# Residual and outputs by rows in a graph layer with a mixture of experts: no turning of x2, and four waits at other places

## The chip, the cores and the metric

The kernel runs on one core of one Trainium2 chip. A core has five engines that work side by side and meet at semaphores: TensorE (PE; its weight loads are shown apart as PEld), VectorE (DVE), ScalarE (ACT), GpSimd (POOL) and SyncE (SP), which here only issues transfers between main memory (DRAM) and the on-chip memory (SBUF). TensorE writes to PSUM, eight banks of 128 x 512 floats. The metric is device microseconds from the first to the last instruction, as the median of the runs.

## The reference

`x` is 4096 x 128, `adj` a 4096 x 4096 matrix of weights. Everything is float32.

```
# layer 1: graph layer on the ball
h    = mobius_matvec(W, layernorm(x)); h = mobius_add(h, expmap0(bias))
s    = adj @ logmap0(h)                       # 4096 x 4096 @ 4096 x 128
x2   = x + expmap0(relu(logmap0(expmap0(s)))) # with projections: a gain for each row
# layer 2: a network with 16 experts, an expert for each group of 64 rows
h    = relu(layernorm(x2) @ Wi.T + bi)        # 256 wide
for l in 0, 1:
    h = relu(h @ Ws[l].T + bs[l] + h @ Wr[l, e].T + br[l, e] + h)   # e: the group's expert
out  = x2 + h @ Wo.T + bo
```

What is computed is the same before and after the change. `x2` is needed twice: normalised and turned (features on the partitions) as the input of layer 2, and once more as the residual that is added to the outputs.

## The kernel before, in words

All numbers of lines are those of the kernel before.

The graph product is tiled into 8 blocks of 512 rows of the result (`BLOCKS`, `ROWS`). A block is a sum over 32 tiles of 128 columns of `adj` (`KT`), in 8 chunks `c` of 4 tiles. In block 0 all tiles are single float32 products (L1283). In blocks 1 to 7 the first 28 tiles are products of split values: ScalarE rounds the unit to `adj_hi` (L566), VectorE makes the rest `adj_lo` (L996), and TensorE sums three products (L1295 to L1297); the last 4 tiles (L1274) are again single float32 products. `adj` comes in units of 512 KB through a ring of seven, issued by SP (L402); SP waits until VectorE has made `adj_lo` of the unit that held the place before.

Each engine has one queue that it runs in order; the order is written out by hand, and positions in it are given by the chunk at which a step stands (constants such as `PE_TURN_AT`).

**Block 0.** VectorE makes the factors of the first layer, then `sum_quad` adds the bias to four tiles of the tangent vectors at a time (L695); TensorE waits for each tile's sum (`xt_sum`). `sum_quad(0)` waits for `wload`, the semaphore of six loads: the bias as a row on all partitions, `Wi`, `bi`, `Wo`, `bo`, `Ws`. Beside the sums VectorE makes the tables of the experts' groups: `tables()` is a generator of 23 steps, and `sum_quad(g, others)` runs `others` of them behind each tile's sum. Two of its steps wait for TensorE: one for `slots_of_groups` (semaphore `slot_mm`, called after chunk 4), one for `tables` on TensorE (`tables_mm`, after chunk 5). Behind the sums stand the `lo_quad` steps, then block 1.

**Blocks 1 to 7.** Beside block `b`, the rows of block `b - 1` are made: turned on TensorE (L1244), squared on ScalarE, their gains on VectorE (`post`, steps 0 to 3) with two roots on GpSimd (L462, L468), `x2 = gain * row + x` in place in `xr` (L1053), and the mean and variance. Beside block `b + 1` they are normalised (L1072) and turned (`turn_ln`, L1252). `turn_x2` (L1259) turns x2 itself too, four 128 x 128 transposes; ScalarE copies them to `x2t_out` (L604), and GpSimd stores that to `x2t_dram` (L466). GpSimd also loads the next block's rows of x into the other half of `xr` (L459), in runs of 512 bytes. The last two blocks' turned x2 stay on the chip in `x2t_late`.

**After the last block.** TensorE makes h0 from the normalised blocks (L1329, parts `n` = 0 to 17, each with an activation on ScalarE or VectorE), while VectorE finishes block 7: `post` step 1, a wait for the tables, a wait for all four loads of the experts' weights (`wr_loaded`), two loads of registers, `post` steps 2 and 3, the first expert's weights (`expert_weights`, L1122: expert plus shared), then the normalisation of the last rows (L1151). TensorE turns those ahead of part 13 (L1340), and turns the last block's x2 before part 14.

**The experts.** A pipeline of 40 slots of 128 rows: GpSimd gathers, TensorE two layers (L1360, L1368), ScalarE the activations, VectorE the weights' sum and the scatter.

**The outputs.** Features stay on the partitions: for each of 8 blocks two products of 512 columns with `Wo` as the weights (L1400), then one VectorE pass that adds `bo` (a value for each partition) and the turned x2 (L1192), then a store of 256 KB (L419). The host turns the result back.

## Time and profile before

| what | value |
|---|---|
| median of 3 runs | 340.9 us (340.23 to 341.32) |
| the profiled execution, its own time | 343.04 us |
| its span, from first to last instruction | 341.6 us |
| TensorE busy | 323.3 us (95%) |
| weight loads busy | 250.1 us (73%) |
| VectorE busy | 278.3 us (81%) |
| ScalarE busy | 232.6 us (68%) |
| GpSimd busy | 90.9 us (27%) |
| read from DRAM, written | 84.33 MB, 3.67 MB |

The stages by the clock of the profile: to 30.7 us the factors, to 61.45 block 0, to 228.5 blocks 1 to 7, to 251.3 the sums of h0, to 322 the experts, then the outputs. The profile names an instruction by its engine, its line, what it writes and reads by the program's names (`banks` is PSUM, `raw` the ring of units and later h2, `xm` the tangent vectors and later the turned normalised rows, `f_h` and `f_w` an expert's rows and weights). A float32 product stands as two records. In the timelines "x4" says that four instructions of the kind are merged in one row, and the bracket gives the idle time of the engine ahead of it with what ended it; "issue" is a wait for nothing that the profile shows. Shares of busy time are averages over stages with different limits, so the places are read one by one.

### The profile page before, as it was taken

To read this page: it belongs to the slowest core of one execution; us is meant where nothing else is said; L and a number is where in the kernel's file an instruction comes from. 1 tells how busy PE (TensorE), PEld (TensorE's weight loads), DVE (VectorE), ACT (ScalarE), POOL (GpSimd) and SP (SyncE) were. 2 spreads that over 40 slices of the span, in tenths; PEclk is the share of its full clock that TensorE was granted. 3 is DMA by queue.
4 is the path that set the end of the run, shared out by engine and by line. 5 is a ranking of instruction groups with operands and counts; after the bars stand their busy time and mean duration, and the time that the engine had idled before them with its cause. 6 is when DMAs were issued, how large, how long until landed. Compare 5 with 4: busy or idle time off the path is not lost.

```text
span 341.6 us, 6578 instructions
## 1 busy us (share of the span) xinstructions
PE 323.3 (95%) x1685; PEld 250.1 (73%) x1685; DVE 278.3 (81%) x767; ACT 232.6 (68%) x569; POOL 90.9 (27%) x130
## 2 busy tenths in 40 slices
PE   6967989999999999999999999999799999999896
PEld 6954434786886886886877868854399999999842
DVE  3997998789989889898889898864759999999433
ACT  1796794696876967958958958717557777777600
POOL 3100000033432031122310320311258666666000
PEclk9999999999999999999999999999899999999999
DMA  6999987999999999999999999995050000000023
GB/s 193 417 374 407 337 303 235 311 369 374 332 324 414 376 348 404 373 366 411 331 384 392 332 407 384 352 419 227 0 182 6 2 0 0 0 0 0 2 95 152
DMA packets 22757, 88.26 MB, mean 258 GB/s; under 512 B 3152, under 2 KB 3664, under 8 KB 21072
## 3 DMA queue, kind: packets, MB, share of 16 engines
q1 hardware_dynamic: 21616, 84.34, 65.7%
q0 software_dynamic: 1120, 3.67, 3.0%
q8 instruction: 9, 0.15, 0.2%
q14 instruction: 12, 0.10, 0.1%
HBM read 84.33 MB, written 3.67 MB: 258 GB/s over the span
## 4 chain that ended last, share of the span: by engine, by line
PE 75%; DVE 7%; SPq 5%; issue 4%; DMA 3%; ACT 3%; POOL 2%; POOLq 0%; DVEq 0%; ACTq 0%
PE banks L1295 12%; PE banks L1297 12%; PE banks L1296 12%; PE banks L1360 11%; PE banks L1368 10%; PE banks L1274 8%; PE banks L1400 4%; DMA ws<-ws_t 3%; PE banks L1283 2%; DVE xm L695 2%; POOL ga L462 1%; PE banks L1329 1%; ACT adj_hi L566 1%; PE banks L1259 1%; DVE adj_lo L996 1%
## 5 line engine op out<-in xcount | busy, mean ns | idle before, releaser
L996 DVE TENSOR_TENSOR adj_lo<-raw,adj_hi 128x1024 fp32r<-128x1024 f32 x98 | 116.5, 1228 | 16.7 <-ACT adj_hi L566 14.1
L566 ACT ACTIVATE adj_hi<-raw 128x1024 fp32r<-128x1024 f32 x98 | 102.3, 1065 | 33.1 <-DMA raw<-adj_t 19.8
L1295 PE MATMUL banks<-adj_hi,xt_hi 128*128 128x512 f32 x196 | 80.5, 411 | 0.4 <-DVE adj_lo L996 0.4
L1297 PE MATMUL banks<-adj_hi,xt_lo 128*128 128x512 f32 x196 | 76.5, 391 | 0.0
L1296 PE MATMUL banks<-adj_lo,xt_hi 128*128 128x512 f32 x196 | 76.4, 390 | 0.0
L1122 DVE TENSOR_TENSOR f_w<-weff,ws 128x1028 f32<-128x1028 f32 x40 | 49.4, 1237 | 5.7 <-POOL f_h L494 2.6
L494 POOL COPY f_h<-h 128x128 f32 x80 | 46.6, 613 | 25.3 <-PE banks L1360 17.7
L1295 PEld LDWEIGHTS banks<-adj_hi,xt_hi 128*128 128x128 f32 x196 | 36.8, 188 | 9.4 <-issue 1.9
L1296 PEld LDWEIGHTS banks<-adj_lo,xt_hi 128*128 128x128 f32 x196 | 36.9, 188 | 8.8 <-issue 1.7
L1297 PEld LDWEIGHTS banks<-adj_hi,xt_lo 128*128 128x128 f32 x196 | 36.8, 188 | 8.0
L1360 PE MATMUL banks<-f_h,f_w 128*128 128x128 f32 x320 | 42.2, 275 | 0.2 <-issue 0.2
L1368 PE MATMUL banks<-work,f_w 128*128 128x128 f32 x320 | 42.1, 275 | 0.0
L1360 PEld LDWEIGHTS banks<-f_h,f_w 128*128 128x128 f32 x320 | 38.9, 192 | 0.4 <-issue 0.4
L1368 PEld LDWEIGHTS banks<-work,f_w 128*128 128x128 f32 x320 | 38.8, 192 | 0.0
L672 ACT ACTIVATE sq<-banks,f_w 128x128 f32<-128x128 f32 x80 | 25.0, 363 | 13.3 <-PE banks L1368 13.3
L672 ACT ACTIVATE work<-banks,f_w 128x128 f32<-128x128 f32 x80 | 29.4, 367 | 5.2 <-PE banks L1360 1.1
L1274 PE MATMUL banks<-raw,xm 128*128 128x512 f32 x64 | 28.8, 592 | 0.0
L462 POOL TENSOR_TENSOR ga<-ga,f_expo 128x8 f32<-128x8 f32 x8 | 14.2, 1773 | 53.3 <-DVE ga L1036 53.3
L468 POOL TENSOR_TENSOR rstd_b<-var_b,f_expo 128x4 f32<-128x4 f32 x8 | 13.0, 1631 | 56.0 <-DVE var_b L1066 56.0
L1283 PE MATMUL banks<-raw,xm 128*128 128x512 f32 x56 | 25.4, 604 | 1.7 <-DVE xm L695 1.7
L459 POOL DMA_DIRECT2D xr<-x x7 | 5.5, 791 | 78.9 <-PE banks L1259 62.7
L1179 DVE COPY raw<-sq 128x128 f32 x80 | 20.9, 301 | 3.8 <-ACT sq L672 3.8
(210 smaller groups left out, 380.0 us busy)
## 6 DMA issues: line engine op xcount, KB each, us to landing
raw<-adj_t SPq DMA_DIRECT2D x112, 512.0 KB, 6.1
weff<-wr_t SPq DMA_DIRECT2D x4, 2056.0 KB, 17.9
raw<-adj_t SPq DMA_DIRECT2D x8, 1024.0 KB, 8.0
xm<-x SPq DMA_DIRECT2D x4, 512.0 KB, 6.6
xt_in<-x_t SPq DMA_DIRECT2D x4, 512.0 KB, 8.3
xr<-x POOLq DMA_DIRECT2D x8, 256.0 KB, 8.1
x2t_dram<-x2t_out POOLq DMA_DIRECT2D x6, 256.0 KB, 6.9
xm<-x2t_dram SPq DMA_DIRECT2D x1, 1536.0 KB, 6.8
```

Of the source, the lines that this page charges most:

```text
L494: nc.gpsimd.tensor_copy(f_h0[q][:, :].rearrange("p (k g n) -> p k g n", k=KH, g=2)[:, :, g, :], h0[:, :, bass.ds(src[g], GR)]).then_inc(ga ...
L566: nc.scalar.activation(adj_hi[:, part_of(par, h), :], unit[h % RING], ACT.Copy).then_inc(hi_made, 1)
L672: nc.scalar.activation(dst[:, k * P:(k + 1) * P], bank[first + k][:, 0:P], ACT.Relu, bias=weights[:, at:at + 1]).then_inc(made, 1)
L996: V.tensor_tensor(adj_lo[:, at, :], unit[h % RING], adj_hi[:, at, :].bitcast(F32), ALU.subtract).then_inc(lo_made, 1)
L1122: V.tensor_tensor(f_w[q][:, :].rearrange("p (k n) -> p k n", n=HB), weff[:, :, bass.ds(e, 1), :].rearrange("p k a n -> p k (a n)"), ws[:, ...
L1274: mm = T.matmul(bank[par][:, :], xm[:, t, :], last[:, k * ROWS:(k + 1) * ROWS], start=False, stop=(t == KT - 1))
L1283: mm = T.matmul(bank[par][:, :], xm[:, t, :], unit[half % RING][:, k_in * ROWS:(k_in + 1) * ROWS], start=(t == 0), stop=False)
L1295: T.matmul(bank[par][:, :], xt_hi[:, t, :], hi, start=(t == 0), stop=False)
L1296: T.matmul(bank[par][:, :], xt_hi[:, t, :], lo, start=False, stop=False)
L1297: mm = T.matmul(bank[par][:, :], xt_lo[:, t, :], hi, start=False, stop=False)
L1360: mm = T.matmul(bank[to + m][:, 0:P], weights(w, 0, k, m), h[:, k * P:(k + 1) * P], start=(k == 0), stop=(k == KH - 1))
L1368: mm = T.matmul(bank[to + m][:, 0:P], weights(w, 1, k, m), h[:, k * P:(k + 1) * P], start=(k == 0), stop=(k == KH - 1))
```

## The change

- The residual stays by rows. `turn_x2`, `copy_x2t`, `x2t_out` as a buffer of it and `x2t_late` go. GpSimd stores `xr` itself, and does so behind the root of the variances; the blocks 6 and 7 are not stored, their residual is read from `xr`. The next load of x into `xr` waits for the normalisation two blocks back and for the store before it. x comes from a copy that the host lays out by block and partition, in runs of 2 KB.
- The outputs are made by rows: h2 is the weight, `Wo` the moving matrix, 64 products of 128 columns; `bo` is a row on all partitions; VectorE adds it and the residual in two passes; the last block is in two halves, so there are nine chunks.
- The bias row is loaded ahead of the adjacency units, with a semaphore of its own, and `sum_quad(0)` waits for that alone.
- `slots_of_groups` and `tables` are called on TensorE after tiles 21 and 25 instead of 19 and 23; `sum_quad(4)` runs two steps of the tables behind each sum instead of one.
- In the tail VectorE waits for the experts' weights later: for the first layer's two loads behind `post` step 3, for the second layer's two behind the last normalisation. The first expert's weights are summed in two halves (`weight_sum`), one before and one after that normalisation.

```diff
+SLOTS_AT, TABLES_AT = 21, 25
+OUTPUTS = [(b * TILES, TILES) for b in range(BLOCKS - 1)] + [(KT - TILES, TILES // 2), (KT - TILES // 2, TILES // 2)]
...
-        x2t = xnt[:, 0:N - 2 * ROWS]
+        x2 = xnt[:, 0:N - 2 * ROWS]
...
-        WLOADS = 6
+        WLOADS = 5
...
             load_xt(3)
+            sp.dma_start(b_bc[:, :], bias.rearrange("(a n) -> a n", a=1).to_broadcast([P, D])).then_inc(b_loaded, 16)
             for r in range(RING):
...
-            sp.dma_start(b_bc[:, :], bias.rearrange("(a n) -> a n", a=1).to_broadcast([P, D])).then_inc(wload, 16)
...
-            sp.dma_start(bo_col[:, :], bo.rearrange("(p a) -> p a", a=1)).then_inc(wload, 16)
+            sp.dma_start(bo_bc[:, :], bo.rearrange("(a n) -> a n", a=1).to_broadcast([P, D])).then_inc(wload, 16)
...
-            sp.dma_start(x2t, x2t_dram[:, 0:N - 2 * ROWS]).then_inc(x2t_loaded, 16)
-            for c in range(BLOCKS):
-                sp.wait_ge(o_made, c + 1)
-                sp.dma_start(out_t[:, c * ROWS:(c + 1) * ROWS], f_o[c % 4]).then_inc(o_stored[c % 4], 16)
+            sp.dma_start(x2.rearrange("p (b n) -> p b n", n=ROWS), x2_dram.rearrange("b p n -> p b n")).then_inc(x2_loaded, 16)
+            for n, (tile, count) in enumerate(OUTPUTS):
+                sp.wait_ge(o_made, n + 1)
+                b, q = tile // TILES, tile % TILES
+                sp.dma_start(out_rows[b, :, q * D:(q + count) * D], f_o[n % 4][:, 0:count * D]).then_inc(o_stored[n % 4], 16)
...
                 if not last:
-                    wait(pool, x2_turned, b)
-                    pool.dma_start(xr[:, 1 - par, :, :], x[bass.ds(b * ROWS + ROWS, ROWS), :].rearrange("(q p) d -> p q d", p=P)
+                    wait(pool, ln_ready, b)
+                    wait(pool, x2_stored, b * 16)
+                    pool.dma_start(xr[:, 1 - par, :, :], x_rows[bass.ds(b + 1, 1), :, :, :].rearrange("a p q d -> (a p) q d")
                                    ).then_inc(xr_loaded[1 - par], 16)
...
-                if not (isinstance(b, int) and (b == 0 or b == BLOCKS - 1)):
-                    pool.wait_ge(x2t_copied, b)
-                    pool.dma_start(x2t_dram[:, bass.ds(b * ROWS - ROWS, ROWS)], x2t_out[:, :]).then_inc(x2t_stored, 16)
                 pool.wait_ge(var_ready, b + 1)
                 nc.gpsimd.tensor_tensor(rstd_b[:, :, :], var_b[:, :, :], expo_b, ALU.pow).then_inc(rstd_ready, 1)
+                if not (isinstance(b, int) and b >= BLOCKS - 2):
+                    pool.dma_start(x2_dram[bass.ds(b, 1), :, :].rearrange("a p n -> (a p) n"),
+                                   xr[:, par, :, :].rearrange("p q d -> p (q d)")).then_inc(x2_stored, 16)
...
-                        wait(act, x2t_stored, (b - 2) * 16)
-                        copy_x2t(b - 2, x2t_out[:, :])
...
                 if g == 0:
-                    dve.wait_ge(wload, 16 * WLOADS)
+                    dve.wait_ge(b_loaded, 16)
...
-                    sum_quad(4)
+                    sum_quad(4, 2)
...
+            def weight_sum(e, q, which):
+                return V.tensor_tensor(f_w[q][:, which.start * HB:which.stop * HB].rearrange("p (k n) -> p k n", n=HB),
+                                       weff[:, which, bass.ds(e, 1), :].rearrange("p k a n -> p k (a n)"),
+                                       ws[:, which, :], ALU.add)
...
             dve.wait_ge(meta_ready, 1)
-            dve.wait_ge(ws_made, LAYERS * KH + 1)
-            for lk in range(LAYERS * KH):
-                dve.wait_ge(wr_loaded[lk], 16)
             first_values = [registers(mybir.EngineType.DVE, dve_rows, s, 1, EXPERTS) for s in range(2)]
...
             dve.wait_ge(half_used, (BLOCKS - 1) * HALVES)
-            expert_weights(first_values[0][0], 0)
+            dve.wait_ge(ws_made, LAYERS * KH + 1)
+            for lk in range(KH):
+                dve.wait_ge(wr_loaded[lk], 16)
+            weight_sum(first_values[0][0], 0, slice(0, KH))
             dve.wait_ge(rstd_ready, BLOCKS)
...
+            for lk in range(KH, LAYERS * KH):
+                dve.wait_ge(wr_loaded[lk], 16)
+            weight_sum(first_values[0][0], 0, slice(KH, LAYERS * KH)).then_inc(w_summed, 1)
             dve.wait_ge(last_turned, 1)
...
+                V.tensor_tensor(o.rearrange("p (q d) -> p q d", d=D),
+                                bank[WO_BANK + n % 4][:, 0:count * D].rearrange("p (q d) -> p q d", d=D),
+                                bo_bc[:, :].rearrange("p (a d) -> p a d", a=1).to_broadcast([P, count, D]),
+                                ALU.add).then_inc(o_biased, 1)
+                dve.wait_ge(o_biased, n + 1)
+                V.tensor_tensor(o, o, residual(tile, count), ALU.add).then_inc(o_made, 1)
...
+                            if t == SLOTS_AT:
+                                slots_of_groups()
+                            if t == TABLES_AT:
+                                tables()
...
-                    if first and c == 4:
-                        slots_of_groups()
-                    if first and c == 5:
-                        tables()
...
                         turn_ln(b - 2)
-                        turn_x2(b - 2, par)
...
             turn_ln(BLOCKS - 2)
-            turn_x2(BLOCKS - 2, 0)
...
-            turn_x2(BLOCKS - 1, 1)
...
+            for n, (tile, count) in enumerate(OUTPUTS):
+                if n >= 4:
+                    pe.wait_ge(o_made, n - 3)
+                for q in range(count):
+                    for k in range(KH):
+                        at = (tile + q) * P
+                        mm = T.matmul(bank[WO_BANK + n % 4][:, q * D:(q + 1) * D], h2[:, k, at:at + P], wo_sb[:, k, :],
+                                      start=(k == 0), stop=(k == KH - 1))
                 mm.then_inc(wo_done, 1)
```

## Rows read from the trace of the kernel before

**Rows 1.** Windows by stage: length, busy time and records by engine, clock, transfers

```profile
61.45:85.05 23.60, 23.24 (x97) 17.59 (x97) 19.99 (x37) 18.82 (x34) 5.26 (x4) 1.00 0.96 360
...
132.87:156.77 23.90, 23.90 (x105) 18.50 (x105) 21.59 (x41) 18.72 (x36) 4.99 (x4) 1.00 1.00 377
...
228.51:251.27 22.76, 19.82 (x70) 11.59 (x71) 11.68 (x42) 12.87 (x28) 4.13 (x4) 0.93 0.29 124
...
251.27:324.22 72.95, 71.70 (x641) 71.52 (x641) 64.61 (x118) 54.05 (x160) 46.03 (x78) 1.00 0.06 22
```

**Rows 2.** Timeline of block 0: start, duration, engine, line, operation, count, idle before

```profile
29.14 1.28 ACT L560 ACTIVATE xm<-xm,sc 128x128 f32<-128x128 f32 x4 [1.22 <-DVE sc L880]
...
30.23 0.35 DVE L695 SCALAR_TENSOR_TENSOR xm<-b_bc,sc,xm 128x128 f32<-128x128 f32 x1 [1.13 <-DMA ws<-ws_t]
...
50.03 0.27 PE L1230 MATMUL banks<-rc,rl 64*64 64x1 f32 x2 [1.30 <-DVE rl L948]
...
51.51 0.87 DVE L695 SCALAR_TENSOR_TENSOR xm<-b_bc,sc,xm 128x128 f32<-128x128 f32 x3
...
54.42 0.35 DVE L964 COPY mrow<-banks 1x200 f32<-1x200 f32 x1 [1.44 <-PE banks L1236]
...
54.70 0.67 DVE L1016 TENSOR_TENSOR xt_lo<-xm,xt_hi 128x512 fp32r<-128x512 f32 x1
...
58.70 4.63 DVE L996 TENSOR_TENSOR adj_lo<-raw,adj_hi 128x1024 fp32r<-128x1024 f32 x4
```

**Rows 3.** Chain of waits, in block 5: start, duration, what

```profile
165.90 0.44 PE banks L1259 x4
```

**Rows 4.** Block 4: ScalarE, VectorE, GpSimd; landing of x2 stores, x loads

```profile
151.21 1.06 ACT L566 ACTIVATE adj_hi<-raw 128x1024 fp32r<-128x1024 f32 x1 [2.12 <-DMA raw<-adj_t]
...
151.33 1.14 DVE L1053 SCALAR_TENSOR_TENSOR xr<-rl,ga,xr 128x128 f32<-128x128 f32 x4
...
153.97 1.97 POOL L468 TENSOR_TENSOR rstd_b<-var_b,f_expo 128x4 f32<-128x4 f32 x1 [6.94 <-DVE var_b L1066]
...
168.71 1.66 POOL L462 TENSOR_TENSOR ga<-ga,f_expo 128x8 f32<-128x8 f32 x1 [0.89 <-DVE ga L1036]
...
DMA to landing us min/median/max: 6.7/6.9/10.6
...
xr<-x POOLq DMA_DIRECT2D x8, 256.0 KB, 8.1
```

**Rows 5.** Timeline between the last block and the experts

```profile
230.99 11.32 PE L1329 MATMUL banks<-xm,wi_sb 128*128 128x512 f32 x26
...
236.07 0.20 ACT L596 ACTIVATE ga<-ga 128x4 f32<-128x4 f32 x1
...
238.76 0.17 DVE L695 SCALAR_TENSOR_TENSOR ga<-ga 128x4 f32<-128x4 f32 x1 [4.02 <-issue]
...
243.59 1.11 DVE L1151 TENSOR_SCALAR sq<-xr,mv_b,rstd_b 128x128 f32<-128x128 f32 x4 [0.90 <-POOL rstd_b L468]
...
244.25 0.95 PE L1340 MATMUL banks<-ident,sq 128*128 128x128 f32 x4 [1.94 <-DVE sq L1151]
...
246.12 1.06 PE L1259 MATMUL banks<-ident,xr 128*128 128x128 f32 x4
...
246.98 2.94 PE L1329 MATMUL banks<-xm,wi_sb 128*128 128x256 f32 x8
```

**Rows 6.** Windows of 1 us in that stage: last columns clock, transfer share, GB/s

```profile
236.00:237.00 1.00, 1.00 (x4) 0.38 (x3) 0.00 (x0) 0.92 (x3) 0.00 (x0) 1.00 0.16 66
...
247.00:248.00 1.00, 1.00 (x4) 0.82 (x4) 0.00 (x0) 0.06 (x1) 0.00 (x0) 0.50 0.00 0
```

**Rows 7.** Timeline of the outputs, and one group of a shape

```profile
324.22 14.00 PE L1400 MATMUL banks<-raw,wo_sb 128*128 128x512 f32 x32 [1.24 <-DVE raw L1179]
...
338.26 0.75 DVE L1192 SCALAR_TENSOR_TENSOR rl<-banks,bo_col,x2t_late 128x512 f32<-128x512 f32 x1 [0.97 <-PE banks L1400]
...
L1119 DVE TENSOR_SCALAR h<-banks,bi_sb 128x256 f32<-128x256 f32 x2 | 1.0, 484 | 2.2 <-PE banks L1329 2.2
```

More of the change, by code:

```diff
@@ L96, with build @@
 BOUNDED = "the tables are made from clamped routes and from counts below GROUPS"
-def build(nc, x, x_t, adj_t, w, bias, route, wi_t, bi, wr_t, ws_t, wo_t, bo, x2t_dram, out_t):
+def build(nc, x, x_t, x_rows, adj_t, w, bias, route, wi_t, bi, wr_t, ws_t, wo_t, bo, x2_dram, out_rows):
     with ExitStack() as ctx:
@@ L133, in build @@
         ga = sb("ga", [P, 16, TILES])
-        x2t_out = sb("x2t_out", [P, ROWS])
-        w_sb, wt_sb = x2t_out[:, 0:D], x2t_out[:, D:2 * D + 1]
+        front = sb("front", [P, ROWS])
+        w_sb, wt_sb = front[:, 0:D], front[:, D:2 * D + 1]
         AT = 2 * D + 1
@@ L207, in build @@
         w_loaded = sem("w_loaded")
+        b_loaded = sem("b_loaded")
         wload = sem("wload")
@@ L280, in build @@
         wo_done = sem("wo_done")
+        o_biased = sem("o_biased")
         scattered = sem("scattered")
@@ L1119, in h0_part @@
                 V.tensor_scalar(h0[:, k, tokens], sums, bi_sb[:, k:k + 1], 0.0, ALU.add, ALU.max).then_inc(h0_on_dve, 1)
+            def weight_sum(e, q, which):
+                return V.tensor_tensor(f_w[q][:, which.start * HB:which.stop * HB].rearrange("p (k n) -> p k n", n=HB),
+                                       weff[:, which, bass.ds(e, 1), :].rearrange("p k a n -> p k (a n)"),
+                                       ws[:, which, :], ALU.add)
             def expert_weights(e, q):
-                V.tensor_tensor(f_w[q][:, :].rearrange("p (k n) -> p k n", n=HB),
-                                weff[:, :, bass.ds(e, 1), :].rearrange("p k a n -> p k (a n)"),
-                                ws[:, :, :], ALU.add).then_inc(w_summed, 1)
+                weight_sum(e, q, slice(0, LAYERS * KH)).then_inc(w_summed, 1)
             normalise(BLOCKS - 2, 0)
@@ L1182, in _, with residual @@
             pipeline(dve, iteration)
-            dve.wait_ge(x2t_copied, BLOCKS)
-            dve.wait_ge(x2t_loaded, 16)
-            for c in range(BLOCKS):
-                dve.wait_ge(wo_done, c + 1)
-                if c >= 4:
-                    dve.wait_ge(o_stored[c % 4], c // 4 * 16)
-                late = c - (BLOCKS - 2)
-                rest = x2t[:, c * ROWS:(c + 1) * ROWS] if late < 0 else x2t_late[:, late * ROWS:(late + 1) * ROWS]
-                V.scalar_tensor_tensor(out=f_o[c % 4], in0=bank[WO_BANK + c % 4], scalar=bo_col[:, :], in1=rest,
-                                       op0=ALU.add, op1=ALU.add).then_inc(o_made, 1)
+            def residual(tile, count):
+                if tile < (BLOCKS - 2) * TILES:
+                    return x2[:, tile * D:(tile + count) * D]
+                q = tile % TILES
+                return xr[:, tile // TILES % 2, q:q + count, :].rearrange("p q d -> p (q d)")
+            dve.wait_ge(x2_loaded, 16)
+            for n, (tile, count) in enumerate(OUTPUTS):
+                dve.wait_ge(wo_done, n + 1)
+                if n >= 4:
+                    dve.wait_ge(o_stored[n % 4], n // 4 * 16)
+                o = f_o[n % 4][:, 0:count * D]
+                V.tensor_tensor(o.rearrange("p (q d) -> p q d", d=D),
[4 more added lines that the diff above has]
+                V.tensor_tensor(o, o, residual(tile, count), ALU.add).then_inc(o_made, 1)
         @block.tensor
@@ L1253, in turn_ln @@
                 mm.then_inc(ln_turned, 1)
-            def turn_x2(b, par):
-                wait(pe, x2t_copied, b)
-                for q in range(TILES):
-                    mm = T.transpose(bank[6][:, q * P:(q + 1) * P], xr[:, par, q, :], ident[:, :])
-                mm.then_inc(x2_turned, 1)
             def block_step(b, par):
@@ L1382, in iteration @@
                     pe.wait_ge(w_summed, s + 1)
-                    if isinstance(s, int) and s == 1:
-                        pe.wait_ge(x2t_copied, BLOCKS)
                     if live(s - 2):
@@ L1395, in _ @@
             pe.wait_ge(scattered, 2 * SLOTS)
-            for c in range(BLOCKS):
-                if c >= 4:
-                    pe.wait_ge(o_made, c - 3)
-                for k in range(KH):
-                    mm = T.matmul(bank[WO_BANK + c % 4], wo_sb[:, k, :], h2[:, k, c * ROWS:(c + 1) * ROWS],
-                                  start=(k == 0), stop=(k == KH - 1))
+            for n, (tile, count) in enumerate(OUTPUTS):
+                if n >= 4:
+                    pe.wait_ge(o_made, n - 3)
[4 more added lines that the diff above has]
+                                      start=(k == 0), stop=(k == KH - 1))
                 mm.then_inc(wo_done, 1)
```

33 lines of the change are left out of this document (13 added, 20 removed).

## The prediction

> **What bounds the kernel now.** I read the busy time by stage first [rows 1]. From block 2 on TensorE has no idle time: 23.90 of 23.90 us in a block (the row of block 4 stands for six alike). Block 1 loses 0.36 us. In the stage between the last block and the experts TensorE is busy 19.82 of 22.76 us, and its clock is not full (0.93). The experts are TensorE again, 71.70 of 72.95 us. So an edit pays in three ways: it takes TensorE's own work away, it closes one of the few gaps, or it keeps the clock up. Then the timelines of the places that the diff touches: block 0 [rows 2], a block's transposes in the chain of waits [rows 3], GpSimd's and the ring's timing in a block [rows 4], the last normalisation [rows 5, 6] and the outputs [rows 7].
>
> **Block 0: the bias, and the sums for the tables.** VectorE's first sum waits 1.13 us, until 30.23, for the last of the loads counted in `wload` [rows 2]. With the bias on its own semaphore it waits only for ScalarE's first scaled tile: 29.14 + 0.39 (1.28 for four in a row is 0.32 each, and a little more for the first to come out) = 29.53. That is 0.70 earlier, and the chain on VectorE behind it moves with it. TensorE's second gap is 1.30 us at `slots_of_groups`. That call now stands two tiles later and its input is made four table steps earlier, so the gap goes: VectorE ends that input before tile 24, TensorE reaches the call after tile 21. By its own work TensorE would end block 0 at 61.45 - 0.70 - 1.30 = 59.45.
>
> But look at what is late next. VectorE makes the tables beside the sums, and there its step that waits for `tables_mm` now stands after the sum of tile 28 instead of behind the sum of tile 31 and `lo_quad(2)`. It takes the table sums over at 54.42 now; later at 54.42 - 0.70 - 1.30 + two tiles of 0.86 = 54.14. From there to the first `adj_lo` VectorE needs 58.70 - 54.42 = 4.28 now, and later also the three sums (0.87) and one `lo_quad` (0.67) that used to be done ahead: 5.82. So it starts `adj_lo` at 59.95, ends the first 1.2 later (four take 4.63) at 61.15, and TensorE, free since 59.45, waits 1.7 us for it. Block 1 begins at 61.15 instead of 61.45; with a restart after the wait I take **-0.2 us**. The ends: -2.0 (TensorE's own gaps, if VectorE overlaps more than I see) and +0.7 (VectorE's 1.5 more with only half of the earlier start).
>
> **The loop: no transposes of x2.** Four transposes in each of blocks 2 to 7, 0.44 us a time on the chain [rows 3], six times: **-2.6 us**. ScalarE's copies go too; it was not the bound. What is late next is the adjacency ring: ScalarE already waits 2.12 us for a unit at 151.21 [rows 4], while the transfer engines' share is 1.00 [rows 1]. That unit is the first of a block that TensorE begins at 156.77; ScalarE, then VectorE take 1.06 and 1.23 on it, so some 3 us are spare. The blocks' rows of x come in pieces of 2 KB instead of 512 B, which can only help. The ends are -2.6 and 0 (the ring takes it all).
>
> GpSimd's queue is reordered, and what queues behind its new wait matters. The load of the next rows waits for the normalisation two blocks back and for the store before it; behind it stands the root of the norms, for which VectorE waits in order. The store will be issued behind the root that ends at 153.97 + 1.97 = 155.94; in the places that it had it landed 6.7 to 10.6 us after its issue: 162.6 to 166.5. The next root of the norms runs at 168.71, with the load right ahead of it [rows 4]. So the load goes no later than now and the root is not held: nothing.
>
> **Between the last block and the experts.** The last `turn_x2(6)` ahead of the sums for h0 goes: 0.44. Thirteen sums run from 230.99 for 11.32 us, and then TensorE waits 1.94 for the normalised last rows [rows 5]. Why are those late? VectorE stood 4.02 us, until 238.76, though the tanh that its step 2 needs was there at 236.07 + 0.20. The transfer rate runs out between 236 and 237, at 66 GB/s [rows 6]: the last expert weights landed there, and behind their wait two register loads ran. The change moves that wait behind the normalisation. Then the step starts at about 236.0 (tanh, itself 0.44 earlier, or the register loads, whichever is last) and the rows follow 243.59 - 238.76 = 4.83 later: 240.8, two of four tiles normalised by 241.5. TensorE gets there at 242.31 - 0.44 = 241.87. The gap of 1.94 closes. The weights' sum in two halves costs VectorE 0.67 each (a two-operand pass over 512 columns, `lo_quad` [rows 2]): the first is covered by GpSimd's root, the second ends at 242.6, before the copy that TensorE needs at about 244. `turn_x2(7)`, 246.12 to 246.98, goes: 0.86. And the clock: after that gap it fell to 0.50 [rows 6], the lower of its two levels, and the last eight records took 2.94; at the upper level a record of 512 columns takes 11.32 / 26 = 0.435, one of 256 half of that, eight 1.74. Without the gap that is 1.20 back, and about 0.4 on the records just before. 0.44 + 1.94 + 0.86 + 1.20 + 0.4 = 4.84, less 0.15 for what VectorE does late: **-4.7 us**. The ends: -5.2, and -1.3 (the two transposes alone).
>
> **The outputs.** TensorE goes from 32 records of 512 columns, 14.00 us [rows 7], to 64 products of 128 columns, 128 records. The experts' records have that shape and a new weight each time: 71.70 / 641 = 0.112 us [rows 1], so 14.3: +0.3. VectorE's one pass of 0.75 out of PSUM becomes two, that and 0.67 from SBUF, 1.4 for a chunk of 512 columns for which TensorE takes 1.79, so hidden but for the end. There: chunk 6 is done 1.79 before TensorE ends, VectorE leaves it 0.35 before the end, then each half chunk costs 0.48 (one pass out of PSUM over 256 columns [rows 7]) and 0.38 with a wait between: it ends 1.3 after TensorE, now 0.79 (338.26 + 0.75 against 338.22). +0.5; the last store has half the bytes: -0.1. Sum **+0.7 us**, from 0.2 (passes overlapped) to 1.6 (each pass 0.75 and nothing overlapped).
>
> The Trainium skill speaks against this edit. Its page "TensorE: Matmul & The Clock Gate", section "Back-to-back issue gap", gives 81 ns for a sustained matmul of 128 columns with its weight load and 131 ns for one of 512; four for one would be 2.5 times, an estimate of some 35 us for this stage instead of 14. The experts' rows do not bear that out: their weight loads are busy 71.52 us wholly beside the 71.70 of the products.
>
> **The sum.** -0.2 - 2.6 - 4.7 + 0.7 = -6.8. The profiled execution took 343.04 (span 341.6), so 336.2 for it; the median of the runs is 340.9, 2.1 below, and the difference belongs to both: **334.1 us**.
>
> **Rivals.**
> (a) Block 0's gain is whole: VectorE's table steps slip in elsewhere. For: they are short, and VectorE waits 1.44 us for the tables today. Against: the order of one engine's queue, counted above. 334.1 - 1.8 = 332.3.
> (b) The new gap of 1.7 us ahead of block 1 drops the clock. For: 1.94 us did that ahead of the last sums. Against: it is shorter, and the 1.30 at the slots left block 1 at 1.00 [rows 1, 2]. Price as measured there, 1.2 to 1.6, less block 1's slack of 0.36: 335.1.
> (c) The transfers set the loop's pace, so the transposes were hidden anyway. For: share 1.00. Against: no block shows TensorE waiting. 334.1 + 2.6 = 336.7.
> (d) The last rows stay late: the 4.02 us are the register loads, which stay ahead of step 2. For: the trace does not name what ended that wait. Against: the transfers that end just there. The gain is 1.3 for 4.7: 337.5.
> (e) Slower: the store that GpSimd's load now waits for lands late, in each block. The load lands 8.1 us after its issue and is needed at 151.33 + 23.9 = 175.2 [rows 4], so nothing happens while the store lands within 175.2 - 8.1 - 155.9 = 11.2 of its issue; TensorE has the 3 us of the ring more in hand. From 11.2 + 3 + 1.2 = 15.4 us on each of six blocks loses 1.2 or more, over the 6.8 together: 341.9 and above. The rows show 10.6 at most. The skill's page "SBUF — State Buffer", section "SBUF: two separate sides", says that a transfer issued from GpSimd gets no descriptors while VectorE holds the port that both share; no run here shows a transfer held so.
> (f) Weight loads that no longer hide in the outputs, as the page on TensorE would have it: 128 loads of 0.11 bare add 14 us, 348.
>
> **How the numbers follow.** Forecast 0.50, (a) 0.12, (b) 0.09, (c) 0.10, (d) 0.09, (e) 0.04, (f) 0.01, two misses at once (339 to 341) 0.05. Faster, by over 0.3% (1.0 us, about what can be told from no change here): 0.92; within it 0.03; slower 0.05. The range 331.8 to 337.3 holds the forecast, (a), (b), (c) and part of (d): over 0.8.
>
> **What would show it.** Block 0: the first sum at about 29.5, no gap at the slots, but a gap of 1.7 ahead of block 1, ended by `adj_lo`. Loop: blocks of 23.46 us, with no idle time. Last stage: VectorE's wait after the gains about 1.2 us, no gap before the last transposes, clock 1.0 throughout, 18 us from the last block to the experts. Outputs: 14.3 us on TensorE, 1.3 from its end to VectorE's. The prediction is wrong if blocks stay at 23.9, if TensorE still waits for the last rows, or if the outputs take 16 us or more.

## The result, and the profile after

The kernel after takes **337.81 us** (336.91 to 337.88), the kernel before in the same comparison 340.67 (340.23 to 341.32): ratio 0.9908, 95% interval 0.9884 to 0.9932. Forecast were 334.1 with a range from 331.8 to 337.3. Faster came true, the size did not: 2.9 us off instead of 6.8. The profiled execution of the kernel after took 337.88 (span 336.4), in line with its timed runs, whereas that of before took 343.04 and lay 2.1 above its own. One later run of the kernel before, 345.14 us at a mean clock of 0.990, counts as slow and is left out below.

The windows by stage of the kernel after answer [rows 1]. Columns as there: stretch, length, busy time of TensorE, its weight loads, VectorE, ScalarE and GpSimd with instructions, granted clock, transfer share, GB/s.

```profile
61.74:85.62 23.88, 23.51 (x97) 17.84 (x98) 21.24 (x38) 18.49 (x33) 5.26 (x4) 1.00 0.95 353
...
132.44:156.03 23.59, 23.59 (x103) 18.00 (x101) 21.60 (x41) 18.18 (x34) 5.11 (x4) 1.00 1.00 387
227.45:245.22 17.77, 16.85 (x62) 9.63 (x63) 11.68 (x43) 11.79 (x26) 3.16 (x4) 1.00 0.27 117
245.22:318.51 73.29, 71.70 (x640) 71.51 (x640) 64.72 (x118) 54.05 (x160) 46.09 (x78) 1.00 0.06 22
318.51:336.40 17.89, 14.56 (x128) 14.37 (x128) 11.21 (x18) 0.00 (x0) 0.00 (x0) 1.00 0.31 119
```

Against [rows 1]: the stage ahead of the experts lost 4.99 us and keeps its clock. Block 4 is 23.59, not the forecast 23.46, with TensorE busy all through; blocks 2 to 7 together are 141.83 (85.62 to 227.45) against 143.46, so 1.63 came out where 2.64 was forecast. Block 1 got 0.28 longer by this cut of the stages, the experts 0.34 longer with the same 71.70 of TensorE. The outputs take 0.51 more (17.89 against 341.6 - 324.22 = 17.38).

Block 0 and block 1's start on the timeline of the kernel after (answers [rows 2]):

```profile
30.32 0.35 DVE L694 SCALAR_TENSOR_TENSOR xm<-b_bc,sc,xm 128x128 f32<-128x128 f32 x1 [0.55 <-ACT xm L567]
...
50.47 0.27 PE L1244 MATMUL banks<-rc,rl 64*64 64x1 f32 x2
...
54.85 0.35 DVE L963 COPY mrow<-banks 1x200 f32<-1x200 f32 x1 [1.85 <-PE banks L1250]
...
60.39 2.34 DVE L995 TENSOR_TENSOR adj_lo<-raw,adj_hi 128x1024 fp32r<-128x1024 f32 x2
61.74 0.47 PE L1306 MATMUL banks<-adj_hi,xt_hi 128*128 128x512 f32 x1 [1.57 <-DVE adj_lo L995]
```

The first sum waits for ScalarE, no longer for a load; there is no gap at the slots; and a new one of 1.57 stands ahead of block 1, ended by VectorE. That is the picture of the prediction, but later than it said: 0.79 us at the first sum, 0.44 at `adj_lo`, 0.59 at block 1.

The same kernel's block 4 in the timelines of VectorE, GpSimd and TensorE:

```profile
144.66 0.17 DVE L1035 TENSOR_SCALAR ga<-ga 128x8 f32<-128x8 f32 x1
144.77 2.48 DVE L995 TENSOR_TENSOR adj_lo<-raw,adj_hi 128x1024 fp32r<-128x1024 f32 x2
144.91 2.61 POOL L469 TENSOR_TENSOR ga<-ga,f_expo 128x8 f32<-128x8 f32 x1 [4.50 <-DVE ga L1035]
147.56 0.17 DVE L1039 TENSOR_TENSOR ga<-ga 128x8 f32<-128x8 f32 x1 [0.31 <-POOL ga L469]
...
148.86 2.36 DVE L995 TENSOR_TENSOR adj_lo<-raw,adj_hi 128x1024 fp32r<-128x1024 f32 x2
...
150.16 0.47 PE L1306 MATMUL banks<-adj_hi,xt_hi 128*128 128x512 f32 x1
```

GpSimd's root of the norms takes 2.61 us here, 1.66 in [rows 4]. VectorE waits 0.31 for it, its next passes come later, and TensorE's first record of the seventh chunk (150.16) is 0.47 long where its neighbours are 0.39: it stopped short for a moment, too short to count as idle.

The last stage and the outputs (answer [rows 5, 7]):

```profile
234.79 0.16 DVE L694 SCALAR_TENSOR_TENSOR ga<-ga 128x4 f32<-128x4 f32 x1 [1.12 <-ACT ga L603]
...
240.64 0.60 PE L1345 MATMUL banks<-ident,sq 128*128 128x128 f32 x4
241.08 2.77 PE L1334 MATMUL banks<-xm,wi_sb 128*128 128x512 f32 x10
...
318.51 14.56 PE L1403 MATMUL banks<-wo_sb,raw 128*128 128x128 f32 x128 [1.59 <-DVE raw L1185]
...
333.90 0.42 DVE L1207 TENSOR_TENSOR work<-work,xr 128x256 f32<-128x256 f32 x1
```

VectorE's wait fell from 4.02 to 1.12 us and now ends with the tanh; TensorE has no gap there. But the gap ahead of the outputs is 1.59 where it was 1.24 [rows 7].

### The profile page after: what moved, and what is told of

Its sections match the earlier page's. It is cut to its first block, busy times and chain, and to the rows that moved or that the text cites. A ratio compares the mean times of both kernels' runs of the same rounds, so it can differ in the third digit from the quotient of the medians.

```text
span 336.4 us, 6704 instructions
## 1 busy us (share of the span) xinstructions
PE 320.3 (95%) x1749; PEld 254.3 (76%) x1749; DVE 284.4 (85%) x778; ACT 229.4 (68%) x561; POOL 94.4 (28%) x130
## 4 chain that ended last, share of the span: by engine, by line
PE 84%; DVE 7%; ACT 5%; issue 1%; POOL 1%; DVEq 0%; POOLq 0%; ACTq 0%
PE banks L1306 12%; PE banks L1308 12%; PE banks L1307 12%; PE banks L1364 11%; PE banks L1372 10%; PE banks L1281 7%; PE banks L1290 7%; PE banks L1334 4%; PE banks L1403 4%; PE banks L1220 2%; DVE adj_lo L995 1%; ACT sq L520 1%; ACT adj_hi L573 1%; PE banks L1266 1%; DVE sc L694 1%
## 5 line engine op out<-in xcount | busy, mean ns | idle before, releaser
L1121 DVE TENSOR_TENSOR f_w<-weff,ws 128x1028 f32<-128x1028 f32 (+1 forms) x41 | 49.6, 1211 | 5.8 <-POOL f_h L501 2.6
L469 POOL TENSOR_TENSOR ga<-ga,f_expo 128x8 f32<-128x8 f32 x8 | 19.8, 2481 | 74.9 <-DVE ga L1035 74.9
L472 POOL TENSOR_TENSOR rstd_b<-var_b,f_expo 128x4 f32<-128x4 f32 x8 | 11.9, 1494 | 50.7 <-DVE var_b L1065 50.7
L1281 PEld LDWEIGHTS banks<-raw,xm 128*128 128x128 f32 x64 | 12.1, 190 | 12.5 <-issue 11.7
```

The costliest lines, as they stand in the source:

```text
L1121: return V.tensor_tensor(f_w[q][:, which.start * HB:which.stop * HB].rearrange("p (k n) -> p k n", n=HB), weff[:, which, bass.ds(e, 1), :] ...
L1281: mm = T.matmul(bank[par][:, :], xm[:, t, :], last[:, k * ROWS:(k + 1) * ROWS], start=False, stop=(t == KT - 1))
```

## The experiments

Times are medians of the timed runs beside the kernel before on the same chip. The kernel before had 87 runs in these experiments, from 338.9 to 343.8 with a median of 341.0; its median moved between 340.7 and 341.2 from one comparison to the next. The kernel after had ten with those of the result, from 336.7 to 338.0, median 337.5. Most of its variants were timed in other comparisons than it was itself, so a difference of some tenths between them is not told by the times; there the traces carry the argument.

**Where 2.1 us went: the kernel before once more.** No edit.

> The kernel before, unchanged, profiled and timed once more. The question is where 2.1 us of the predicted gain went: the first profiled execution of it took 343.04 us against 340.2 to 341.3 in its other runs, with a mean granted clock of 0.994 and a fall to 0.50 at 246 to 249 us, ahead of the experts. Theory A: that fall was a thing of that one execution, and most runs of this kernel do not have it. Then a new profile takes 340.5 to 341.5, the stage from the last block to the experts is 20.8 to 21.4 us instead of 22.76, and the runs of the kernel before have a granted clock of 0.998 or more. Rival B: the fall comes in every execution of it, and the profile adds 2 us for other reasons. Then the stage is 22.5 to 23 again and the clock 0.993 to 0.996 in most runs.

Its profiled execution shows the same gap of 2 us as in [rows 5], and no fall of the clock behind it:

```profile
245.08 0.95 PE L1340 MATMUL banks<-ident,sq 128*128 128x128 f32 x4 [2.04 <-DVE sq L1151]
...
246.73 0.60 PE L1259 MATMUL banks<-ident,xr 128*128 128x128 f32 x4
247.17 1.89 PE L1329 MATMUL banks<-xm,wi_sb 128*128 128x256 f32 x8
```

The windows of 1 us of that profile (answer [rows 6]; the clock stands third from the end):

```profile
246.00:247.00 1.00, 1.00 (x6) 0.47 (x5) 0.93 (x2) 0.07 (x1) 0.00 (x0) 1.00 0.00 0
247.00:248.00 1.00, 1.00 (x8) 0.92 (x6) 0.83 (x2) 0.62 (x1) 0.00 (x0) 1.00 0.00 0
```

From the first transposes of that stage to the experts it is 20.50 us here (229.92 to 250.42) and 22.09 in the first profile (229.18 to 251.27): the fall was worth 1.6. Of the 87 runs of this kernel 7 took over 342.5, each with a mean clock of 0.990 to 0.995; no other run above 341 has one so low (three at 340.0 to 340.6 have 0.995 as well, so a low mean alone is not this loss). So the median does not hold the fall. Theory A holds, with one miss: this profile's 342.19 was above the 341.5 that it allowed (block 1 began 0.5 later, and one block took 24.15).

**The tail's edits alone, on the kernel before.**

```diff
-            for lk in range(LAYERS * KH):
-                dve.wait_ge(wr_loaded[lk], 16)
...
-            expert_weights(first_values[0][0], 0)
+            for lk in range(KH):
+                dve.wait_ge(wr_loaded[lk], 16)
+            weight_sum(first_values[0][0], 0, slice(0, KH))
...
+            weight_sum(first_values[0][0], 0, slice(KH, LAYERS * KH)).then_inc(w_summed, 1)
```

> The kernel before with one part of the change alone: the waits for the experts' weights moved behind the last normalisation, and the first sum of weights in two halves. Both theories: VectorE's wait of 4.02 us ahead of the last step 2 shrinks to about 1.2, TensorE's gap of 1.94 us ahead of the last transposes goes. Theory A (the clock fall behind that gap is not in most runs): 1.8 us faster than before, 338.9. Rival B (it is in every run): 1.94 + 1.6 less 0.15 = 3.4 us faster, 337.3. Rival C (the wait moves but VectorE's own chain fills the gap): less than 0.8 us, 340 or more.

339.36, ratio 0.9964 (0.9945 to 0.9984): 1.2 us faster by the ratio, where A said 1.8 and the interval holds both. The gap went, as A and B have it; B's 3.4 is excluded. From the first transposes to the experts it is 17.95 here (229.77 to 247.72). Its 12 runs lie between 338.7 and 339.9, where the kernel before spreads over 5 us.

**The same edits undone, on the kernel after.**

> The kernel after with the tail's waits undone: VectorE again waits for all four loads of the experts' weights ahead of the last step 2, and sums the first expert's weights in one pass. Theory A (the tail is worth its gap alone, as no clock fall comes behind it in most executions): TensorE waits for the last rows again, 1.94 and 0.44 more since it arrives earlier by one turn, less 0.35 that the tail's version loses at the end of the experts (a gap of 1.59 there against 1.24): 2.0 slower than the kernel after, 339.4 to 339.9, clock 1.0. Rival B (the clock falls behind the gap): 341 and a clock of 0.995. Rival C (the tail is worth little once the turns are gone): under 338.5.

337.21 (336.8 to 338.9), no slower than the kernel after: rival C. By the trace the stage from the first transposes to the experts is 1.05 longer (18.15 against 17.10) and the experts 0.34 shorter. The wait came back shorter, and with it a gap of 0.56 instead of 2:

```profile
234.47 0.16 DVE L694 SCALAR_TENSOR_TENSOR ga<-ga 128x4 f32<-128x4 f32 x1 [2.20 <-issue]
...
239.97 0.95 PE L1341 MATMUL banks<-ident,sq 128*128 128x128 f32 x4 [0.56 <-DVE sq L1153]
```

In this kernel the transfers run out at about 232.5, 5.8 us after the last block's transposes begin; in the first profile of before that is 7.8. So the parts of the change overlap: with x2 by rows, the experts' weights land earlier, and the tail's wait has less to give. The gap at the end of the experts is 1.24 again here (below).

**Why they land earlier: three tries on the kernel before.** The loads of x in pieces of 2 KB; the store behind the second root; both layouts.

```diff
-  x[bass.ds(b * ROWS + ROWS, ROWS), :].rearrange("(q p) d -> p q d", p=P)
+  x_rows[bass.ds(b + 1, 1), :, :, :].rearrange("a p q d -> (a p) q d")
```

> The kernel before with one thing of the change: the blocks' rows of x are loaded from the array that has them in pieces of 2 KB, not 512 B. In the kernel after, the experts' weights landed some 3 us earlier against TensorE's work, so that the tail's waits had less left to gain. Theory A (the pieces make that): the loads of rows land some 5 us after their issue instead of 8.1, the transfers end about 2 us earlier, TensorE's gap of 1.94 ahead of the last transposes shrinks to under 1, 339.5 to 340. Rival B (the earlier landing comes from the loads' place in the queues, or from the shorter blocks): the gap stays at 1.9 and the time at 340.9.

```diff
-                if not (isinstance(b, int) and (b == 0 or b == BLOCKS - 1)):
-                    pool.wait_ge(x2t_copied, b)
...
                 nc.gpsimd.tensor_tensor(rstd_b[:, :, :], var_b[:, :, :], expo_b, ALU.pow).then_inc(rstd_ready, 1)
+                if not (isinstance(b, int) and (b == 0 or b == BLOCKS - 1)):
+                    pool.wait_ge(x2t_copied, b)
...
```

> The kernel before with its store of x2 issued behind GpSimd's second root of a block (some 12 us after the load of the rows) and not behind the first (3 us after it), which is where the change has it. Theory A (load and store slow each other when they are issued close together): the store lands some 4.5 us after its issue instead of 6.9 and the load some 5.5 instead of 8.1, the experts' weights land 2 us earlier against the last block's end, TensorE's gap of 1.9 ahead of the last transposes shrinks below 1.2. Rival B (the distance plays no part): landing times and gap as before, 340.9.

```diff
-        nc.dram_tensor("x2t_dram", (D, N), F32, kind="Internal").ap(),
+        nc.dram_tensor("x2t_dram", (BLOCKS - 2, P, ROWS), F32, kind="Internal").ap(),
```

> The kernel before with both layouts of the change: the rows of x come in pieces of 2 KB, and each store of x2 goes to one contiguous 256 KB instead of 128 pieces 16 KB apart. Theory A (the layout of the two transfers is what frees time on the transfer engines; the loads' pieces alone left the landing at 7.5 and the time at 341.0): store 4.5 and load 5.5 us to landing, the weights land 2 us earlier, the gap shrinks below 1.2. Rival B: both as before, 340.9.

341.01 (0.9998), 340.5 (0.9986, 0.9960 to 1.0013) and 340.8 (0.9994, 0.9970 to 1.0017): none can be told from no change. Loads landed after 7.5, 7.9 and 7.4 us (median), stores after 6.6, 5.2 and 6.9; in the kernel after it is 4.9 and 4.1. TensorE's gap was 1.4, 1.0 and 0.7 in these profiles. So the distance shortens the store's way and not the load's, and neither theory is met whole. One profile of each cannot tell these gaps from chance: the kernel before with only its root moved (below) has 1.49. What makes the landing in the kernel after early stays open.

**The root of the norms asked for one chunk earlier, on the kernel after.**

```diff
-DVE_NORMALISE_AT, DVE_MAX_AT, DVE_GAINS_AT, DVE_X2_AT = 2, 4, 5, 6
+DVE_NORMALISE_AT, DVE_MAX_AT, DVE_GAINS_AT, DVE_X2_AT = 2, 3, 5, 6
```

> The kernel after with VectorE asking for the norms one chunk earlier (behind its fourth part of a block, where it stands idle for 0.69 us, and not behind its fifth). Theory A (the blocks take 23.60 and not 23.46 us because GpSimd's root of the norms runs 2.6 us beside VectorE's two passes and VectorE then waits 0.31 us for it): the wait goes, VectorE's part behind it starts 0.3 earlier, TensorE no longer stops short at the seventh part, blocks of 23.46, 6 x 0.14 = 0.8 us off: 337.0. Rival B (the transfers set the pace of the loop): blocks stay 23.60, ScalarE waits that much longer for its units, 337.8. Rival C (the root collides with the next pass and holds VectorE itself): the pass behind it becomes longer, blocks 23.6 or more.

336.02 (335.4 to 336.5). Timeline of a block, and its window:

```profile
140.15 1.66 POOL L469 TENSOR_TENSOR ga<-ga,f_expo 128x8 f32<-128x8 f32 x1 [1.46 <-DVE ga L1035]
140.67 4.85 DVE L995 TENSOR_TENSOR adj_lo<-raw,adj_hi 128x1024 fp32r<-128x1024 f32 x4 [0.61 <-ACT adj_hi L573]
145.44 0.16 DVE L1039 TENSOR_TENSOR ga<-ga 128x8 f32<-128x8 f32 x1
```

```profile
130.72:154.20 23.48, 23.48 (x103) 18.07 (x101) 21.65 (x42) 18.19 (x34) 4.46 (x4) 1.00 0.99 379
```

The root starts while VectorE stands idle, takes 1.66, and nobody waits for it; all six blocks are 23.48. Theory A, and more than its 0.8: block 1, too, went from 23.32 to 22.74 (first product to first product).

**The same on the kernel before, as a control.**

> The kernel before with the norms asked for one chunk earlier, as a control of the first correction. Theory A (the change itself brought the collision into blocks 2 to 7, by taking away ScalarE's copy in whose shadow VectorE was idle while GpSimd's root began): here only block 1, which has no such copy, gets shorter, by up to 0.6 us; the six blocks stay at 23.91 and the time is 340.3 to 340.9. Rival B (the collision was there all along and the correction is worth the same before as after): blocks of 23.7 or less, 1.5 us or more faster, 339.2.

339.84, ratio 0.9967 (0.9936 to 0.9997). Block 1 went from 23.61 to 23.05 by the new profile of before, the six blocks stayed at 23.90 to 23.92: theory A, though the time is 0.5 below the 340.3 that it allowed. In the first profile of before VectorE waits for the root in block 1 alone (0.44 us), in that of the kernel after in each of blocks 1 to 7 (0.31 to 0.43): the wait in blocks 2 to 7 is the change's own.

```profile
83.25:107.16 23.91, 23.91 (x107) 18.51 (x105) 21.74 (x42) 18.18 (x35) 10.64 (x8) 1.00 0.97 360
```

**Sums ahead of the tables, on the kernel after.**

```diff
                         if g + 5 < QUADS:
-                            sum_quad(g + 5)
+                            sum_quad(g + 5, 0 if g == 2 else 1)
```

> The kernel after with the last three sums and the third quad's low parts in block 0 put ahead of VectorE's step that waits for TensorE's tables (that step stands behind them, as before the change). Theory A (VectorE's order is what holds block 1 back): VectorE's idle 1.85 us at that step is filled with 1.5 us of sums, the first low part of block 1 comes 1.5 earlier, TensorE's gap of 1.57 ahead of block 1 shrinks below 0.2, block 1 begins at about 60.3 instead of 61.74, and the time falls by 1.3 us: 336.5. Rival B (the transfers set the pace): block 1 begins earlier, but the ring gives it back within the next blocks, and the time stays at 337.8. Rival C (the sums wait for ScalarE, so that nothing is filled): the gap stays.

336.15 (335.5 to 336.6). The timeline at the same three places as above:

```profile
53.73 0.35 DVE L963 COPY mrow<-banks 1x200 f32<-1x200 f32 x1 [0.47 <-PE banks L1250]
...
58.01 5.77 DVE L995 TENSOR_TENSOR adj_lo<-raw,adj_hi 128x1024 fp32r<-128x1024 f32 x5
59.38 0.47 PE L1306 MATMUL banks<-adj_hi,xt_hi 128*128 128x512 f32 x1 [0.34 <-DVE adj_lo L995]
```

VectorE's idle time falls from 1.85 to 0.47, TensorE's gap from 1.57 to 0.34. Theory A; the gap's remainder is a little over the 0.2 that it gave, and block 1 came even earlier, as this execution's ScalarE began its tiles 1.1 earlier (28.68 against 29.80).

**Block 0 undone, on the kernel after.**

```diff
-SLOTS_AT, TABLES_AT = 21, 25
+SLOTS_AT, TABLES_AT = 19, 23
...
-                    dve.wait_ge(b_loaded, 16)
+                    dve.wait_ge(wload, 16 * WLOADS)
...
-                    sum_quad(4, 2)
+                    sum_quad(4)
```

> The kernel after with block 0 as before: the bias among the other loads, the places of the two table steps on TensorE, one table step for each sum. Theory A (the front's edits cancel: the gain of the earlier bias and of the gap at the slots is lost again to VectorE's order ahead of block 1): within 0.4 of the kernel after, 337.4 to 338.2, TensorE's gap of 1.3 at the slots back, the gap ahead of block 1 below 0.4. Rival B (the front is a gain that is spent elsewhere): 339 or more. Rival C (the front is a loss): under 337.2.

337.78 (337.4 to 337.9): theory A by the time. Its profile is no clean look at block 0. The loads came late (VectorE's first sum waits 1.32 us, with 0.55 in the kernel after), and behind a gap of 1.89 on TensorE the clock stood at 0.50 from 32 to 35 us. So TensorE's first 40 records took 19.10 us, 18.00 in the first profile of before; it came to the slots later, and only 0.17 of that gap came back. Block 0 ends at 62.16, with no gap ahead of block 1, which the kernel after begins at 61.74 and 61.87 in its two profiles.

**Both corrections together.** The edits of the two sections above in one kernel.

> The kernel after with both corrections: the norms asked for one chunk earlier, and the last sums of block 0 ahead of VectorE's step that waits for the tables. Theory A (two separate losses, which add): 337.8 - 1.8 - 1.7 = 334.3, blocks of 23.48, block 1 from about 59.4 to 60.3. Rival B (the transfers bind once both are gone): ScalarE's waits for units grow, TensorE stops short for a part in some blocks, 335.3 or more.

334.19 (334.1 to 334.5), ratio to before 0.9800 (0.9777 to 0.9823): 3.4 below the kernel after's 337.5, where they gave 1.5 and 1.4 alone. The two add, and this beats both kernels.

**The pause between the last two scattering copies.** TensorE's gap ahead of the outputs was 1.24 in [rows 7] and in the kernel with the tail undone, 1.59 in each of the kernels above that have the tail's edits. The edit adds to the kernel with both corrections:

```diff
             normalise(BLOCKS - 2, 0)
+            for n in range(3):
+                V.memset(pad[:, n:n + 1], 0.0)
```

> The kernel with both corrections and three writes of one column each to an unused tile on VectorE, where it waits 1.8 to 2.0 us for the last rows: they cost nothing there and move every later instruction of VectorE three places on. Theory A (the pause of 0.26 us between the last two scattering copies, which TensorE's last gap of 1.59 instead of 1.24 shows in each kernel that has the tail's edits, comes with the place of the instructions in the program): the pause moves to another place, the gap is 1.24 again, 0.3 faster than the same kernel without the writes, 334.0. Rival B (it comes with what the copies read and write, or with the other engines): the gap stays 1.59, 334.3.

334.56: the pause did move, from between the copies to ahead of them, where it still holds TensorE (1.61). Three places were too few to hide it; the next kernel has `range(8)`:

> The kernel with both corrections and eight writes of one column to an unused tile where VectorE waits for the last rows, instead of three. With three the pause of 0.35 us had moved from between the last two scattering copies to just ahead of them, and TensorE's gap stayed at 1.61. Theory A (the pause belongs to a place in VectorE's program): five places further on it falls ahead of the wait for ScalarE, where VectorE is idle for 0.73 us anyway, the gap ahead of the outputs is 1.24 again, 0.3 faster than with both corrections alone: 333.9. Rival B (the pause belongs to the last pair of copies): the gap stays 1.6, 334.2 to 334.5.

334.0 (333.6 to 334.8), ratio 0.9777 (0.9747 to 0.9808). Timelines of the end of the experts with both corrections, then with three and with eight writes:

```profile
314.07 0.23 DVE L1185 COPY raw<-sq 128x128 f32 x1 [0.73 <-ACT sq L671]
314.55 0.23 DVE L1185 COPY raw<-sq 128x128 f32 x1 [0.25 <-issue]
314.83 1.38 PE L1403 MATMUL banks<-wo_sb,raw 128*128 128x128 f32 x10 [1.59 <-DVE raw L1185]
```

```profile
314.69 0.36 DVE L1188 COPY raw<-sq 128x128 f32 x2 [1.09 <-ACT sq L672]
315.11 1.16 PE L1406 MATMUL banks<-wo_sb,raw 128*128 128x128 f32 x8 [1.61 <-DVE raw L1188]
```

```profile
314.50 0.36 DVE L1188 COPY raw<-sq 128x128 f32 x2 [0.73 <-ACT sq L672]
314.91 0.49 PE L1406 MATMUL banks<-wo_sb,raw 128*128 128x128 f32 x2 [1.24 <-DVE raw L1188]
```

By these three traces the pause belongs to a place in VectorE's program, not to the copies; what makes it stays open. The trace shows the 0.35; the gain in the median is below what these runs can tell.

**The kernel after once more**, for its spread.

> The kernel after, unchanged, profiled and timed once more, for the spread of its runs beside those of the kernel before (338.9 to 342.9 in 35 runs). Theory A (the spread of the kernel before comes from its wait for the last weights, which ends with the transfers and is gone here): a spread of about 1.2 us, 336.8 to 338.0, as with the tail's edits alone (338.7 to 339.9). Rival B (the spread comes from block 0, where the start of block 1 differs between profiles from 60.5 to 61.7): 2 us or more.

337.08 (336.7 to 338.0), ratio 0.9867 (0.9837 to 0.9897). Its spread is 1.3 us. The eight kernels with the tail's edits spread over 0.4 to 1.3 us; of the six without, five over 2 to 5 and one (both layouts) over 1.1. The numbers of runs differ (5 to 12, and 87 of the kernel before). That speaks for theory A, and the gap ahead of the last transposes, between 0.6 and 2.0 in seven profiles of such kernels, for the wait as its source; shown it is not.

## Why the prediction was wrong, step by step

**The level.** "The difference belongs to both" failed, and is the largest miss: 2.1 of 3.7. The profiled execution of before was a rare one; 1.6 of its excess was the clock's fall, which the prediction charged to the gap and let the change win back (1.20 + 0.4, and half of the 0.86 of the last turn, which takes 0.44 at the upper clock). A term that only one execution shows was counted against a median of runs that do not have it; the other runs lay at 341.3 and below beside 343.04, and that could be read.

**The loop, -2.6.** The turns went, 0.44 each, but only 0.2 to 0.3 a block came out (23.59 to 23.70 against 23.90): 1.6 in all, 1.0 less than forecast. The step that failed is "ScalarE's copies go too; it was not the bound", with "the root is not held: nothing". ScalarE's copy of 0.6 us had made VectorE idle for 0.42 just when GpSimd began its root. With the copy gone VectorE goes straight on, the root begins beside a running pass and takes 2.61. The profile of before has both cases, block 1 without a copy and block 5 with one; in the second the root of 1.66 in [rows 4] begins while VectorE waits its 0.42:

```profile
73.28 2.36 DVE L996 TENSOR_TENSOR adj_lo<-raw,adj_hi 128x1024 fp32r<-128x1024 f32 x2
73.46 2.58 POOL L462 TENSOR_TENSOR ga<-ga,f_expo 128x8 f32<-128x8 f32 x1 [41.93 <-DVE ga L1036]
...
167.45 0.62 ACT L604 ACTIVATE x2t_out<-banks 128x512 f32<-128x512 f32 x1
...
169.04 2.41 DVE L996 TENSOR_TENSOR adj_lo<-raw,adj_hi 128x1024 fp32r<-128x1024 f32 x2 [0.42 <-ACT adj_hi L566]
```

I followed GpSimd's queue and never asked what ran on VectorE while the root did. Asking for it a chunk earlier gives 23.48, the forecast 23.46. The Trainium skill's page "SBUF — State Buffer", section "SBUF: two separate sides", says that VectorE (with two operands from SBUF) and GpSimd (when it reads SBUF) share a pair of ports as a lock, and that whoever comes second waits out the other's whole instruction. Rows agree for the root: it began 0.14 after a pass of 1.24 and was 0.95 longer, near the 1.1 that was left of the pass. They don't for VectorE, whose two passes grew only from 2.36 to 2.48, and which in the lines above began a pass at 169.04, 0.33 into the root of 168.71.

**Block 0, -0.2.** The order on VectorE was right: the new gap is 1.57 (1.7 forecast), ended by `adj_lo`, and from the first sum to the first `adj_lo` VectorE needs 28.47 before [rows 2] and 30.07 after (28.81 with the sums put first). The clock stayed at 1.00 behind the gap, so rival (b) falls, and (a) too, in the kernel as it is. That block 1 began at 61.74, not 61.15, is no part of the change: ScalarE's first tile came between 28.57 and 29.99 in the sixteen profiles of fourteen kernels, old and new alike. Two sizes were off. From the start of ScalarE's tiles to the first sum it is 0.52, not 0.39. And the 0.70 of the bias is, like the clock's fall, a thing of some executions: of the eight profiles with the old wait, four show VectorE waiting 1.13 to 2.05 us for the loads, and in the other four it waits 0.55 to 0.57, as with the bias on its own semaphore. Counted from ScalarE's tile to TensorE's second product of block 1, the kernel after takes 32.2; before it took 32.4 in the first profile, up to 33.3 in others where the loads were late, and 31.8 to 32.0 where they were not. That the first profiles of the two kernels give the small gain of the forecast is therefore in part luck.

**Block 1** stood in no step. Its 0.28 is where the stages are cut: after a gap its first product begins alone, at 61.74, and without one beside the last product of block 0. From second product to second product block 1 is 23.61 before and 23.65 after. It has no copy of x2 in either kernel, and the earlier root gives 0.56 there even in the kernel before.

**The last stage, -4.7.** 4.99 in the two profiles, but 1.6 of that is the clock. From the first transposes on, the second profile of before has 20.50 and the kernel after 17.10 (228.12 to 245.22): 3.4, of which the two turns and the gap are 0.44 + 0.44 + 2.04 = 2.9, and 0.35 lies between the last transposes themselves (0.95 against 0.60). Steps right: wait 1.12 (1.2 forecast), now ended by tanh, no gap, clock 1.0, a stage of 17.8 (18). What I didn't see is that the part by rows alone would shorten that wait, so that the tail's own part in the kernel after is small.

**The experts, 0:** +0.34, the pause of VectorE between the last two copies, which is not there in the profile of before.

**The outputs, +0.7:** +0.5. TensorE 14.56 (14.3), VectorE's end 1.25 after it (1.3): both as said. The end came 2.08 after VectorE's last pass, 2.59 before, 0.5 less where I took 0.1 for the halved store. Rival (f) falls: weight loads are busy 14.37 us beside the products' 14.56, so the page's dearer short matmul, "TensorE: Matmul & The Clock Gate", section "Back-to-back issue gap" of the Trainium skill, is not what this stage shows.

**The rivals.** (d) came nearest in its time, 337.5, by luck: it falls with the wait's 1.12, which the tanh ends. (c), 336.7, falls too: ScalarE's waits for transfers fell from 19.8 to 8.7 us in all. (e) falls: no wait of GpSimd's load shows, and it lands earlier than before (its own price, six times 1.2, makes 341.3 and not 341.9). The range missed because both misses, the level and the loop, went the same way, and the text gave two misses at once 0.05.

## What to carry to other kernels

When an operation goes from an engine "that was not the bound", look at what stood idle because of it: idle time may have been what let a third engine run undisturbed. Before a term is taken from a profiled execution that lies above its timed runs, ask whether that term is the excess; a second profile of the same kernel would have shown two such terms here, the clock's fall and the late loads. A step that waits for another engine goes behind whatever is ready on the same queue: three sums and a quad put ahead of one wait closed 1.2 us of TensorE's gap here, not much less than the 1.6 that taking 24 transposes out of the loop gave.

## What was not expected of the hardware

- GpSimd's root of 128x8 takes 1.66 us when it begins while VectorE idles, and 2.6 when it begins beside a running two-operand pass of 1.24 (2.2 to 2.7 in blocks 2 to 7 of the control). Its second root takes 1.01 and 1.95 in turn; the 1.95 at 154.06 began 0.14 into such a pass, the 1.01 at 130.45 while VectorE idled.
- A gap of 1.94 us on TensorE was followed by 3 us at the lower clock (0.50) in one profile, one of 2.04 at the same place by none in another. Ahead of block 0 a gap of 1.89 was followed by 3 us of it (block 0 undone), one of 2.40 by none (the tail alone). The new gap of 1.57 to 1.59 ahead of block 1 was followed by none in the four profiles that have it.
- VectorE pauses for 0.25 to 0.35 us near the end of the experts; by three traces the pause moved when instructions were added ahead of it, and it cost TensorE 0.35 where it fell on the path.
